# Router logits from the finished rows inside the dense net, and normalised rows by ScalarE

### What is the reference?

```python
x = x + gnn(layernorm(x)) + mix(layernorm(x))      # gnn ends with: out + ff(out), ff = gelu(out @ W1 + b1) @ W2 + b2
xt = layernorm(x)                                  # (x - mean) / sqrt(var + eps), rows of 256
logits = xt @ Wr + br                              # Wr is 256 x 8
probs = softmax(logits); top_p, top_idx = top_k(probs, 2); weights = top_p / top_p.sum()
xn = (xt - mean(xt)) / sqrt(var(xt) + eps)         # layernorm once more, for the experts
y_e = gelu((xn * ln_g[e] + ln_b[e]) @ W1[e] + b1[e]) @ W2[e] + b2[e]
x = x + sum over the two chosen experts of weight * y_e
```

### What was edited?

The router weights are loaded in setup, and each of their columns has its mean taken away there, so that the mean of a row drops out of the product. In the dense net, step i also transposes the finished row tile i-2 of `acc` and multiplies the transposed tile i-3 by the centred weights; ScalarE copies the transposed tiles out of PSUM, and VectorE copies the 25 logits to SBUF at the end. For this all 25 steps of the net's TensorE program are written out, where 22 were in a loop of two steps per turn. In routing the logits are only multiplied by rstd. The normalised rows `xn` are written by ScalarE, as rstd times row plus shift. ScalarE takes the first four weights' high parts behind them; VectorE takes the low parts at three places of the chain of small operations, one, one and two.

```diff
 # setup
-            dve.wait_ge(s_cols, 32)
+            dve.wait_ge(s_cols, 48)
...
+            dve.wait_ge(s_found, found_router)
+            nc.vector.scalar_tensor_tensor(out=k.wr[:], in0=ps_s[:, 2 * P:2 * P + EXP].unsqueeze(1).to_broadcast([P, KT, EXP]),
+                                           scalar=-1.0 / D, in1=k.wr[:], op0=ALU.mult, op1=ALU.add)
...
+            act.dma_start(k.wr[:], a.e_Wr.rearrange("(k p) e -> p k e", p=P)).then_inc(s_cols, 16)
...
+                    pe.wait_ge(s_cols, 48)
+                    for kt in range(KT):
+                        m = nc.tensor.matmul(ps_s[:, 2 * P:2 * P + EXP], k.ones[:], k.wr[:, kt, :], start=(kt == 0),
+                                             stop=(kt == KT - 1))
+                    m.then_inc(s_found, 1)
 # feed_forward
-        with pe.Fori((head - 1) // 2, (n - 2) // 2) as m:
-            steps(m * 2 + 1, 1, 2)
+        if head < n - 2:
+            with pe.Fori((head - 1) // 2, (n - 2) // 2) as m:
+                steps(m * 2 + 1, 1, 2)
 # nodes_finish
+        def turn_rows(pe, t):
+            pe.wait_ge(f.s_y, t + 1)
+            after(pe, s_xt, t - 1)
+            for kt in range(KT):
+                m = nc.tensor.transpose(ps_t[t % 2][:, kt, :], k.acc[:, t, kt * P:(kt + 1) * P], k.ident[:])
+            m.then_inc(s_turned, 1)
+
+        def logits(pe, t):
+            pe.wait_ge(s_xt, t + 1)
+            for kt in range(KT):
+                m = nc.tensor.matmul(ps_l[:, t, :], xt_t[:, t % 2, kt, :], k.wr[:, kt, :], start=(kt == 0), stop=(kt == KT - 1))
+            m.then_inc(s_logit, 1)
+
+        def rows_out(act, t):
+            act.wait_ge(s_turned, t + 1)
+            after(act, s_logit, t - 1)
+            nc.scalar.copy(xt_t[:, t % 2], ps_t[t % 2][:]).then_inc(s_xt, 1)
...
+        def ready(pe, i, second):
+            if second and i >= 3:
+                logits(pe, i - 3)
+            if second and i >= 2:
+                turn_rows(pe, i - 2)
         f = feed_forward(nc, sb, ps, sem, TILES, 1, "g", ACT.Gelu_apprx_tanh, lambda eng, _: (w, w, w), lambda eng, _: b1, xin,
-                         landed, None)
+                         landed, None, None, TILES - 2, ready)
...
             f.pe(pe)
+            logits(pe, TILES - 3)
+            turn_rows(pe, TILES - 2)
+            turn_rows(pe, TILES - 1)
+            logits(pe, TILES - 2)
+            logits(pe, TILES - 1)
...
             def at_step(i):
+                if i >= 4:
+                    rows_out(act, i - 4)
...
             f.act(act, at_step)
+            for t in range(TILES - 4, TILES):
+                rows_out(act, t)
...
             finished(TILES - 1)
+            dve.wait_ge(s_logit, TILES)
+            nc.vector.tensor_copy(k.logit[:], ps_l[:])
 # route, ScalarE
+            act.wait_ge(s_shift, 1)
             for i in range(TILES):
-                out(i)
-                if i in (3, 7, 11, 15):
-                    high(nc, k, act, i // 4)
+                nc.scalar.activation(xn[:, i, :], k.acc[:, i, :], ACT.Identity, scale=rstd[:, 1, i:i + 1],
+                                     bias=shift[:, i:i + 1]).then_inc(s_xn, 1)
+            for u in range(AHEAD):
+                high(nc, k, act, u)
 # route, TensorE
-            turn(0, 0)
-            for i in range(TILES - 1):
-                turn(i + 1, (i + 1) % 2)
-                logits(i, i % 2)
-            logits(TILES - 1, (TILES - 1) % 2)
 # route, VectorE
-            for i in range(TILES):
-                nc.vector.tensor_scalar(xn[:, i, :], k.acc[:, i, :], mean[:, i:i + 1], rstd[:, 1, i:i + 1],
-                                        ALU.subtract, ALU.mult).then_inc(s_xn, 1)
-
-            for u in range(AHEAD):
-                low(nc, k, dve, u)
-            link(nc.vector.tensor_tensor(back[:], half[:, 1], rstd[:, 0], ALU.mult))
-            link(nc.vector.tensor_scalar(back[:], back[:], 0.5, None, ALU.mult))
+            nc.vector.scalar_tensor_tensor(out=shift[:], in0=mean[:], scalar=-1.0, in1=rstd[:, 1], op0=ALU.mult,
+                                           op1=ALU.mult).then_inc(s_shift, 1)
...
-            dve.wait_ge(s_logit, TILES)
-            link(nc.vector.tensor_tensor(logit[:], ps_l[:], over_e(back[:]), ALU.mult))
+            link(nc.vector.tensor_tensor(logit[:], logit[:], over_e(rstd[:, 0]), ALU.mult))
...
             nc.vector.tensor_tensor(both[:], o1[:], o2[:], ALU.add).then_inc(s_both, 1)
             nc.vector.tensor_tensor(best[:, 2, :], best[:, 1, :], best[:, 0, :], ALU.subtract).then_inc(s_exp_in, 1)
+            low(nc, k, dve, 0)
...
             link(nc.vector.tensor_copy(k.step_word[:], word_f[:]))
+            low(nc, k, dve, 1)
...
             nc.vector.tensor_copy(k.slot_i[:], found[:, 0])
+            for u in range(2, AHEAD):
+                low(nc, k, dve, u)
```

More of the change, by code:

```diff
@@ L234, in setup @@
         made_edges, made_starts, made_maxima, made_diagonal = range(1, 5)
-        found_items, found_turned, found_maxima = range(1, 4)
+        found_router, found_items, found_turned, found_maxima = range(1, 5)
         def chunk(c):
@@ L1275, in nodes_finish @@
             sem("f_" + n) for n in ("over", "rows", "var", "root", "ss", "norm", "acc"))
+        xt_t = sb("l_xt", [P, 2, KT, P])
+        ps_t = [ps(f"l_ps_t{i}", [P, KT, P]) for i in range(2)]
+        ps_l = ps("l_ps_l", [P, TILES, EXP])
+        s_turned, s_xt, s_logit = (sem("l_" + n) for n in ("turned", "xt", "logit"))
+        def turn_rows(pe, t):
[13 more added lines that the diff above has]
+            nc.scalar.copy(xt_t[:, t % 2], ps_t[t % 2][:]).then_inc(s_xt, 1)
         def landed(pe, i, par):
@@ L1439, in route @@
         k.raw = [k.w2[:, EXP - AHEAD + u].rearrange("p n b d -> p (n b d)").bitcast(F32) for u in range(AHEAD)]
-        wr = sb("wr", [P, KT, EXP])
         br = sb("br", [P, EXP])
@@ L1444, in route @@
         var, root, half, rstd = (sb("r_" + n, [P, 2, TILES]) for n in ("var", "root", "half", "rstd"))
-        back = sb("r_back", [P, TILES])
+        shift = sb("r_shift", [P, TILES])
         xn = k.w1[:, XN_EXPERT:EXP].rearrange("p e n k b m -> p (e n k b m)").bitcast(F32)[:, 0:TILES * D].rearrange(
@@ L1448, in route @@
         scratch = sb("r_scratch", [P, CHUNK, D])
-        xt_t = scratch[:, 0:2].rearrange("p a (k m) -> p a k m", k=KT)
         flags = scratch[:].rearrange("p a d -> p (a d)").bitcast(BF16)[:, 0:2 * CHUNK * (P + 2 * SUBS)].rearrange(
             "p (n x) -> p n x", x=P + 2 * SUBS)
-        logit, eq, enc, o1, o2, both, rank = (
-            sb("r_" + n, [P, TILES, EXP]) for n in ("logit", "eq", "enc", "o1", "o2", "both", "rank"))
+        logit = k.logit
+        eq, enc, o1, o2, both, rank = (
+            sb("r_" + n, [P, TILES, EXP]) for n in ("eq", "enc", "o1", "o2", "both", "rank"))
         total, incl = eq, logit
@@ L1472, in route @@
         zero = sb("zero", [P, TILES])
-        ps_t = [ps(f"r_ps_t{i}", [P, KT, P]) for i in range(2)]
-        ps_l = ps("r_ps_l", [P, TILES, EXP])
         ps_r = ps("r_ps_r", [P, TILES, EXP])
@@ L1478, in route @@
         ps_c = ps("r_ps_c", [P, COLS])
-        s_small, s_iota, s_link, s_var, s_root, s_xn, s_turned, s_xt_t, s_logit, s_exp_in, s_exp, s_both, s_rank = (
-            sem(n) for n in ("r_small", "r_iota", "r_link", "r_var", "r_root", "r_xn", "r_turned", "r_xt_t", "r_logit",
+        s_small, s_iota, s_link, s_var, s_root, s_xn, s_shift, s_exp_in, s_exp, s_both, s_rank = (
+            sem(n) for n in ("r_small", "r_iota", "r_link", "r_var", "r_root", "r_xn", "r_shift",
                              "r_exp_in", "r_exp", "r_both", "r_rank"))
@@ L1490, in _ @@
         def _(sp):
-            sp.dma_start(wr[:], a.e_Wr.rearrange("(k p) e -> p k e", p=P)).then_inc(s_small, 16)
             sp.dma_start(br[:], row_on_all(a.e_br)).then_inc(s_small, 16)
@@ L1621, in over_t @@
                 return v.unsqueeze(1).to_broadcast([P, TILES, EXP])
-            dve.wait_ge(s_logit, TILES)
-            dve.wait_ge(s_small, 32)
-            link(nc.vector.tensor_tensor(logit[:], ps_l[:], over_e(back[:]), ALU.mult))
+            dve.wait_ge(s_small, 16)
+            link(nc.vector.tensor_tensor(logit[:], logit[:], over_e(rstd[:, 0]), ALU.mult))
             link(nc.vector.tensor_tensor(logit[:], logit[:], over_t(br[:]), ALU.add))
@@ L1914, in gnn_moe_layer @@
         k.acc_stats = keep(top, "acc_stats", [P, TILES, 6])
+        k.logit = keep(top, "logit", [P, TILES, EXP])
         with ExitStack() as graph:
@@ L1936, in gnn_moe_layer @@
             k.gpre = keep(graph, "gpre", [P, KT])
+            k.wr = keep(graph, "wr", [P, KT, EXP])
             k.x_scale, k.x_shift, k.b_scale, k.b_shift = (
```

### What does the profiler show before the change?

How to read it: one execution, slowest core, us unless ns; L and a number is a source line. 1 busy time by engine, 2 the same in 40 slices (tenths; PEclk the granted TensorE clock), 3 DMA queues, 4 the chain that set the end, 5 groups by cost and what they waited for, 6 DMA issues and landing times. The chain is left out here.

```text
span 1233.7 us, 30391 instructions
## 1 busy us (share of the span) xinstructions
PE 982.9 (80%) x8472; PEld 839.1 (68%) x8473; DVE 841.2 (68%) x1807; ACT 666.0 (54%) x1826; POOL 687.8 (56%) x651
## 2 busy tenths in 40 slices
PE   5728898888677758877479997922999999999993
PEld 3517677777465645655378897911888999998982
DVE  5648786777787757777888886585786555555541
ACT  4527677676666655656356664420864444444440
POOL 2057777777667767776640000004578777777742
PEclk9859999999798888999789999555999999999997
DMA  5445555555555566664000000923653322333324
GB/s 167 139 120 158 159 155 159 159 159 159 142 146 156 159 177 169 174 165 131 1 2 0 0 0 6 368 102 129 181 134 60 49 47 47 51 51 47 46 31 126
DMA packets 78786, 136.70 MB, mean 111 GB/s; under 512 B 15778, under 2 KB 48748, under 8 KB 78496
## 3 DMA queue, kind: packets, MB, share of 16 engines
q0 software_dynamic: 33152, 69.83, 24.9%
q1 hardware_dynamic: 43104, 62.92, 15.9%
q10 hardware_dynamic: 2416, 2.62, 0.7%
HBM read 115.99 MB, written 22.53 MB: 112 GB/s over the span
## 5 line engine op out<-in xcount | busy, mean ns | idle before, releaser
L690 POOL DMA_INDIRECT rows<-table,src_i x384 | 372.7, 971 | 135.3 <-issue 110.0
L1002 PE MATMUL ps_sum<-wx,sel 128*128 128x264 f32 x976 | 268.0, 422 | 74.1 <-DVE wx L760 73.5
L1002 PEld LDWEIGHTS ps_sum<-wx,sel 128*128 128x128 f32 x976 | 188.7, 203 | 120.8 <-DVE wx L760 90.4
L883 ACT ACTIVATE sel<-iota_n,dst_e 128x128 f32 x488 | 155.7, 392 | 183.8 <-PE ps_sum L1002 163.7
L1182 ACT ACTIVATE e_hf<-e_ps_h,e_b 128x256 f32<-128x256 f32 x256 | 100.0, 473 | 148.2 <-PE e_ps_h L1131 148.2
L760 DVE TENSOR_TENSOR wx<-rows,ps_am 128x1024 f32<-128x1024 f32 x122 | 148.5, 1217 | 40.8 <-ACT ps_am L892 38.4
L1143 PE MATMUL e_ps_y<-w,e_hh 128*128 x1024 | 169.4, 273 | 0.0
L1131 PE MATMUL e_ps_h<-e_xh,w 128*128 128x256 bf16 x1024 | 160.7, 275 | 0.5 <-ACT e_hf L1182 0.5
L1777 POOL DMA_INDIRECT sums<-e_y,dest_i x64 | 110.3, 1723 | 71.2 <-DVE e_y L1846 57.3
L183 POOL DMA_INDIRECT xin_rows<-tokens,token_i x64 | 87.3, 1363 | 96.8 <-DVE token_i L1701 74.8
L1143 PE MATMUL e_ps_y<-w,e_hl 128*128 x512 | 139.6, 273 | 0.0
(11 more groups left out here) (348 smaller groups left out, 1885.1 us busy)
## 6 DMA issues: line engine op xcount, KB each, us to landing
dst_all<-dst_f SPq DMA_DIRECT2D x98, 256.0 KB
acc<-in_L_ffn_W_dram SPq DMA_DIRECT2D x12, 1024.0 KB, 6.1
rows<-table,src_i POOLq DMA_INDIRECT x392
w<-in_L_ffn_W_dram SPq DMA_DIRECT2D x4, 1024.0 KB, 9.4
tokens<-w SPq DMA_DIRECT2D x5, 640.0 KB, 9.2
sums<-acc SPq DMA_DIRECT2D x1, 3200.0 KB, 15.4
table<-agg SPq DMA_DIRECT2D x4, 660.0 KB, 4.2
acc<-in_x_dram SPq DMA_DIRECT2D x4, 640.0 KB, 9.6
```

The source lines that it names most:

```text
L690: nc.gpsimd.indirect_dma_start(rows[:, slot, j, :], None, k.table, bass.IndirectOffsetOnAxis(ap=k.src_i[:, j, g:g + 1], axis=0)).then_inc( ...
L883: m = nc.scalar.activation(sel[:, i % RING, j, :], k.iota_n[:, bass.ds(b * P, P)], ACT.Abs, scale=-1.0, bias=k.dst_e[:, j, bass.ds(g, 1)])
L1002: m = nc.tensor.matmul(ps_sum[i % 2][:], sel[:, s, j, :], wx[:, s, j, :], start=(j == 0), stop=(j == JG - 1))
```

### What were the times without the change?

| what | value |
|---|---|
| median of 3 executions | 1235.46 us (1231.08 to 1242.20) |
| profiled execution, its own time | 1235.46 us |
| its span in the trace | 1233.7 us |
| busy over the span | PE 80%, PEld 68%, DVE 68%, ACT 54%, POOL 56% |
| stretch 640:740, steady part of the dense net: PE waits | 4.4 us for `g_xl`, 4.9 us (PEld) for `xin`, two times each |
| stretch 630:740: granted clock of TensorE | 0.98 |
| stretch 766.48:770.54, routing, statistics | DVE busy 3.26 of 4.06 us |
| stretch 770.54:803.42, routing, until the logits are there | PE busy 31.53 of 32.88 us, clock 0.50, DMA 347 GB/s |
| stretch 838.99:846.80, end of routing, until the experts' block begins | DVE busy 2.99, POOL 1.95 of 7.81 us |

### What happened to the run time?

New time over old: 0.9962, so close to no change.

The changed kernel takes 1230.39 us (median of 20 runs, 1225.86 to 1240.40) against 1235.62 us before (20 runs, 1231.08 to 1242.20). The ratio is 0.9962, with a 95% interval of 0.9947 to 0.9978: a small gain, about 5 us, clear of noise. The ratio is the one on record; here and in the experiments it differs from the quotient of the two medians by up to 0.0014. Four executions in the experiments, three of the kernel before and one of another, were from 6% to four times longer than the rest, and the ratios leave them out. The profiled execution after took 1228.79 us, with a span of 1226.9 us.

A forecast was written before the change was run, and what follows sets the result against it. Routing was taken as bound by TensorE's logits, then VectorE's chain, and the dense net by TensorE. Dense net +13 and routing -21.5 gave -8.5 us: 1227 us, 8 times in 10 between 1217 and 1240.

The forecast's parts named there:

- Routing waits for TensorE, at 1.17 us a tile at half clock: Routing before the change: it waits for its logits until 803.4, TensorE giving a tile every 1.17 us at clock 0.50.
- The dense net pays 0.59 us a tile on about 22 steps, 13 us in all: Dense net: a transposed tile with logits costs some 0.59 us at full clock; about 22 TensorE-bound steps make 13 us.
- The tail: End of the dense net: last transposes, copy, logits and copy to SBUF add about 2 us.
- TensorE's two waits for VectorE: Dense net: the stalls at the two statistics batches were to shrink by some 2 us.
- ScalarE writes a row tile in 0.37 us: Routing: 25 rows at about 0.37 us each, estimated from a same-size copy, until 13.9; first high part until 15.8.
- the stall, foreseen at 5.3 us: Routing: after the choice of experts near 10.5, VectorE stalls for ScalarE's rows and first high part until 15.8.
- Routing is about 21.5 us shorter: Routing: to last 57.5 to 61 us instead of 80.3, including 0.5 to 4 us to leave the block.
- The strongest way to a slower kernel: the small matmuls cost the net nearly 1.17 us a tile: Dense net: weight loads, not clock, set the cost; 25 tiles cost 29 us, kernel about 1244 us; over 1% slower: 0.15.
- Normalised rows by ScalarE: Routing: ScalarE writes the 25 rows until 13.9; VectorE stalls for them and the first high part until 15.8.
- setup and experts stay within 1 us: Setup and experts stages: both were to keep their times within 1 us.

### Why was the prediction right, and where its terms were off?

**The main cause of the small gain.** The kernel is 5 us faster because routing no longer makes the router's logits on TensorE at half its clock: the experts are chosen 10.0 us after routing's start, where it took 42.5. Most of these 32.5 us came back elsewhere, 26.6 in all. The dense net is 12.3 us longer, since the same transposes and logits now stand in its steps. The rest of routing is 14.3 us longer: about 8.4 of stall, in which VectorE waits for ScalarE's 25 rows and first high part, and 8.8 of low parts that before were hidden in the wait for the logits, less 1.4 for the rank matmuls, which the stall now covers, and less 1.6 at the block's end. What is left is 5.9 us; the medians show 5.2 and the spans 6.8, with 0.9 from outside these two stages. That the stall is on the path was shown by moving only the first low part behind the expert words: routing fell from 62.1 to 55.0 us and the kernel to 1225.6 us, ratio 0.9901 against 0.9962. That the dense net's growth is TensorE's time was shown by taking the logits out of its steps: a step went from 6.19 back to 5.52 us.

**"Routing waits for TensorE, at 1.17 us a tile at half clock."** Right. With the logits made earlier the wait of 7.56 us went. The low parts, which VectorE had done ahead of it, moved into the chain, as foreseen.

**"The dense net pays 0.59 us a tile on about 22 steps, 13 us in all."** The sum was near, 12.3 us measured, but partly by luck: its terms missed in both directions. The count held: 19 steps and two more tiles behind the start of the last step, 21 in all. The piece was too small: 0.67 us, 0.42 for four small matmuls with their weight loads and 0.25 for two transposes, so 14.1 us. The prediction had halved the 1.17 us of the lower clock, and the same work does not double: with all of it behind the net it took 0.66 us a tile at full clock and 1.17 at half. The tail was 1.4 us longer and not 2. TensorE's two waits for VectorE in the steady part of the net shrank by 1.7 us, from 2.05 and 2.39 to 1.22 and 1.57, where 2 were foreseen. And 1.5 us came back that the prediction did not have: the step behind the second of these waits took 7.07 us before, at a granted clock of 0.77, and 6.21 us after, at 1.00. It took 6.21 or 6.22 us, at 1.00, in all four profiled kernels with the logits inside the steps, and 7.17 us at 0.76 in the one with the logits behind the net. So the fall of the clock is gone only with the logits in the steps; why they keep it up is open.

**"ScalarE writes a row tile in 0.37 us."** This is the step that was mis-sized. The 25 tiles took 12.39 us, 0.50 each, so the first low part began 18.4 us after routing's start and not at 15.8, which an estimate of 0.37 us a tile had given; the stall, foreseen at 5.3 us, was 8.4. (At 0.37 us the tiles would even have been done at 13.4 and not at the 13.9 of the sum.) The duration came from a plain copy out of PSUM; this instruction has the same 256 columns but a scale and a bias read from SBUF, one value a partition. The Trainium skill, "ScalarE: Activation LUTs", section "What ACT_TABLE_LOAD costs", puts an activation with immediate operands at 186 ns and 0.833 ns a column, adds about 93 ns for each such operand and takes 93 ns off for the overlap of neighbours. By these figures one tile is, as an estimate, 186 + 213 + 186 - 93 = 492 ns, and the trace agrees, 12.39 / 25 = 0.496 us.

**"Routing is about 21.5 us shorter."** It was 18.2 us. Of the missing 3.3 us, 2.7 are ScalarE's rows and 1.0 the leaving of the block, 2.85 us against about 1.8 in the sum; the low parts gave 0.4 back, 2.2 us each and not 2.3. At the end of the block the last two low parts run beside GpSimd's first gathers, which begin as soon as the gather list is there. In the timelines of GpSimd, first before and then after the change, these gathers were short before and long after:

```profile
842.07 0.99 POOL L183 DMA_INDIRECT xin_rows<-tokens,token_i  x1 [74.79 <-DVE token_i L1701]
843.36 0.96 POOL L183 DMA_INDIRECT xin_rows<-tokens,token_i  x1 [0.30 <-issue]
```

```profile
832.07 2.73 POOL L183 DMA_INDIRECT xin_rows<-tokens,token_i  x1 [53.81 <-DVE token_i L1718]
835.10 1.87 POOL L183 DMA_INDIRECT xin_rows<-tokens,token_i  x1 [0.30 <-issue]
```

GpSimd's second gather ends at 844.3 us before and at 837.0 us after, and in both kernels the next block begins 2.6 to 2.7 us later. VectorE ends at 836.8 us after the change, so there the two end together. Another place for the last two low parts was not tried. The Trainium skill, "SBUF — State Buffer", section "SBUF: two separate sides", says that a VectorE instruction with two SBUF inputs and a GpSimd instruction that reads SBUF exclude each other. The trace agrees: the low part has two SBUF inputs and takes 2.2 us, the gather reads its list `token_i` from SBUF, and both gathers beside the low parts were longer than alone, by 1.7 and 0.9 us.

**"The strongest way to a slower kernel: the small matmuls cost the net nearly 1.17 us a tile."** It did not happen (its terms, 29 us less 21.5, give 1243 us and not 1244): inside the steps they ran at the full clock. With the same work put behind the net, TensorE kept the full clock for the first eight tiles or so, at 0.66 us each, and then fell to half at 1.17 us each, though it was busy 20.48 of 20.50 us. The kernel then took 1245.5 us, ratio 1.0067. Between the large matmuls of the dense net, in the changed kernel, the same work left the clock at 1.00 from 640 to 774 us.

**"Normalised rows by ScalarE" as a gain of its own.** The prediction had VectorE stall behind these rows, so that taking them off VectorE earns nothing by itself; the runs bear that out and say how much is hidden. With the rows back on VectorE the kernel took 1230.3 us, as much as with them on ScalarE. With the first low part moved as well, the rows' place was worth 8.0 us of routing, 55.0 against 62.9.

The expectation that setup and experts stay within 1 us held for the experts, at 0.5 us, and no difference of setup shows above the spread between runs.

### What carries over to other kernels?

Work that leaves a serial stage for one bound by the same engine still costs its time there; what is gained is the difference of clock and of waits: here the experts were chosen 32.5 us sooner after routing's start, and the dense net paid 12.3. Before counting on a removed wait, list what was hidden in it, because it will stand in the chain afterwards. And an in-order engine that takes over work must not have the next thing the chain needs queued behind that work: here this one place cost 7.1 us of routing, and moving it brought the kernel's median down by 4.8 us, nearly as much as the whole change had gained.

### What did the runs show of the hardware that was not expected?

A TensorE that is busy without a break can still be granted half its clock. Behind the dense net, transposes and 8-column matmuls filled 20.48 of 20.50 us at a granted clock of 0.50 (1.2 GHz), after 5.3 us of the same work at 1.00 (2.4 GHz); the same instructions, 0.67 us in each step of 6.19 us beside large bf16 matmuls, ran at 1.00 from 640 to 774 us.

In the dense net the clock could fall too, although TensorE was busy 7.07 of 7.07 us: in the step behind a wait of 2.39 us it was granted 0.77, and with the logits in the steps, where that wait was 1.57 us, 1.00. The added work of 0.67 us a step so gave back 1.5 us in one of them.

Two short gathers by GpSimd took 2.73 and 1.87 us beside VectorE's two-input instructions of 2.2 us, in the changed kernel and in all four of the experiments, and 0.99 and 0.96 us without them.
